# Expert stage of an attention-and-experts kernel: the subtraction that makes the low f16 parts of the gated values, on GpSimd in place of VectorE

## The chip, the cores and the metric

The kernel runs on one core of a Trainium2 chip. The metric is the device time of one execution, in microseconds. A core has TensorE (PE, matmuls), VectorE (DVE), ScalarE (ACT) and GpSimd (POOL), each with an instruction queue of its own, and SyncE (SP), which issues the DMAs. They meet at semaphores.

## What is computed

```python
xn = _layernorm(x, axis=-1)
x = x + attn(xn, gamma, w_qkv, w_out, pm_k, pm_v) + ffn(xn, w_q, keys, expert_down, expert_up, norm_w)

# ffn, with x of (2, 2048, 256), H = 8 heads, K = 8 picks, 4096 experts
sim1, sim2 = ...                              # scores of two halves of a key
fi, fs = ...                                  # the 8 best experts of each head
wd, wu = expert_down[fi], expert_up[fi]
hidden = gelu(einsum('btd,bthkd->bthk', xn, wd), approximate=False) * relu(fs)
out = einsum('bthk,bthkd->btd', hidden, wu)
```

Attention is windowed (128 queries, 16 extra keys) and fills the first half of the run. The change lies in the second half, the experts.

## The kernel before

The 4096 tokens are 16 blocks (`NI`) of 256 tokens, each of two windows (`W`) of 128. A first loop does attention and the choice of experts for every block, and leaves a table of expert numbers and weights in memory. The second part, the **expert stage**, goes over the 16 blocks again. It gathers nothing: it computes all 4096 experts for every token as dense matmuls and multiplies with a gate that is zero except for the 64 chosen experts.

One block of the expert stage runs as follows.

1. **Down phase.** TensorE makes the product with `expert_down` in 16 steps (`ND2`) of two groups of 128 experts, in PSUM tiles `dps`. To keep f32 accuracy, every operand is split in a high and a low f16 part, and `split3` (L301 to L303) takes three matmuls for one product: low x high, high x low, high x high. ScalarE applies gelu and writes the tile `g`, a view of `early` (L1377).
2. **Gate and up phase**, in 16 pieces (`NP`) of 8 tokens of each half window, 512 elements per partition. For a piece `n`, TensorE makes the gate in PSUM tile `cps` from two one-hot matrices (`c_piece`, L1593, 16 matmuls); VectorE multiplies it into `g` (`times_c`, L1512); ScalarE rounds the result to f16, the high part `tok_h` (L1388); VectorE subtracts, `tok_l` = `g` - `tok_h`, the low part (`low`, L1520). Pieces 0 to 7 are window 0, 8 to 15 are window 1.
3. **Up matmuls** (`up`): 32 groups of 3 matmuls per window, from `tok_h`, `tok_l` and the split `expert_up` (`upw_h`, `upw_l`) into `ups`. They go in eights of 4 groups between the gate pieces: while pieces 0 to 7 of block `i` are made, TensorE does window 1 of block `i - 1`; while pieces 8 to 15 are made, window 0 of block `i`. So before the first up group of window 0 TensorE waits until all eight `tok_l` pieces of that window are there:

```python
if c0 == 0:
    pe.wait_ge(tok_lo, NP * i + 8 * w + 8)
```

The order on TensorE is written out by hand: gate piece `n + 1`, then the up groups of turn `n`. Gate piece `n` waits for `mul_done` of piece `n - 3`, since there are three `cps` tiles.

VectorE also builds the one-hot matrices, in four **units** of 32 picks per block. A unit has four steps: `left` (L1478), `onehot` (L1486), and `right` twice (L1495). All of them are `tensor_tensor` on two f16 or bf16 operands in SBUF. The first three units are built during the down phase; the steps of the fourth stand behind `times_c` of pieces 0, 2, 4 and 6. (In block 0 two units are built ahead, unit 2 at pieces 1 to 4, unit 3 at pieces 5 to 8. Units 2 and 3 lie in the memory of the rows of `expert_up`, called `rows`, so `left` of unit 2 waits for `up_lo`, until GpSimd has read the last of them.) `finish` (L1530) adds a window of `ups` to the output.

GpSimd has, before, only a preparation in this stage: 16 times a scaling of `rows` (L1352) and 16 times the subtraction for `upw_l` (L1356), all in block 0. In the 15 blocks after it GpSimd has nothing to do.

Of the kernel before, what the change touches and what calls it, by code (L numbers as in the profile page):

```python
# [23 lines left out]
ALU = mybir.AluOpType  # L24
# [19 lines left out]
def attention_experts(nc, x, gamma, w_qkv, w_out, pm_k, pm_v, w_q, keys, expert_down, expert_up, norm_w, out):  # L44
    B, S, D = x.shape
    HEADS, PM, DH = pm_k.shape
    EH, NK, _, DK = keys.shape
    INNER = HEADS * DH
    NEXP = expert_down.shape[0]
    KD = D // P  # L50
    NI = B * S // BLK
# [16 lines left out]
    with ExitStack() as whole:  # L68
        def sem(name):
            return whole.enter_context(nc.semaphore(name))  # L70
# [49 lines left out]
        with ExitStack() as ctx:  # L120
            def sb(name, shape, dt):
                return ctx.enter_context(nc.sbuf_tensor(name, shape, dt))

            def ps(name, shape, dt=F32):
# [146 lines left out]
                       ("pm3", "D"), ("wo0", "D")])  # L271
            NU = len(USES)
            UI = {name: n for n, (name, _) in enumerate(USES)}
            NA = sum(e == "A" for _, e in USES)
            ND = NU - NA
            assert NU % 2 == 0
# [932 lines left out]
        with ExitStack() as ctx:  # L1209
# [9 lines left out]
            NP = BLK // 2 // PC  # L1219
# [6 lines left out]
            g = early[:].rearrange("p (w c t) -> p w c t", w=W, t=P)  # L1226
            tok_h = [sb(f"tok_h{w}", [P, LO, P], F16) for w in range(W)]
            tok_l = [sb(f"tok_l{w}", [P, LO, P], F16) for w in range(W)]
# [58 lines left out]
            tok_hi = sem("tok_hi")  # L1287
            tok_lo = sem("tok_lo")
            up_done = [sem(f"up_done{w}") for w in range(W)]
# [6 lines left out]
            def tok_piece(a, n):  # L1296

                w, t0 = n // 8, (n % 8) * 2 * PC
                b = g[:, w] if a is g else a[w][:]
                return b[:, :, t0:t0 + 2 * PC]  # L1300
# [37 lines left out]
            def _(pool):  # L1338
# [15 lines left out]
                for m in range(ND2):  # L1354
# [3 lines left out]
                                       in1=upw_h[:, 2 * m:2 * m + 2].rearrange("p c d -> p (c d)"),  # L1358
                                       op=ALU.subtract).then_inc(up_lo, 1)

            @block.scalar
            def _(act):
                act.preload_act_table(ACT.Gelu)

                act.wait_ge(x_scale, 4)
                for u in range(NT):
                    k, c0 = u % KD, 4 * (u // KD)
                    act.wait_ge(dt_ps, u + 1)
                    act.activation(wd_h[:, c0:c0 + 4, k], turn[u % len(turn)].rearrange("p (c e) -> p c e", c=4),
                                   ACT.Copy, scale=nrm_d[:, k:k + 1]).then_inc(dt_hi, 1)  # L1370

                def body(i, first):
                    for m in range(ND2):
                        act.wait_ge(down_done, ND2 * i + m + 1)
                        if m == 0 and not first:
                            act.wait_ge(tok_lo, NP * i)
                        act.activation(g[:, :, 2 * m:2 * m + 2].rearrange("p w c t -> p c w t"),  # L1377
                                       dps[m % 2][:].rearrange("p c (w t) -> p c w t", w=W),
                                       ACT.Gelu, scale=undo_d[:]).then_inc(gelu_done, 1)
                        if first:  # L1380
                            act.wait_ge(up_scaled, m + 1)
                            act.activation(upw_h[:, 2 * m:2 * m + 2].rearrange("p c d -> p (c d)"),
                                           rows[:, 2 * D * m:2 * D * (m + 1)], ACT.Copy).then_inc(up_hi, 1)
                    for n in range(NP):
                        act.wait_ge(mul_done, NP * i + n + 1)
                        if n % 8 == 0 and not first:
                            act.wait_ge(up_done[n // 8], i)
                        act.activation(tok_piece(tok_h, n), tok_piece(g, n), ACT.Copy).then_inc(tok_hi, 1)  # L1388

                body(0, True)  # L1390
                with act.Fori(1, NI) as i:
                    body(i, False)

            @block.vector
            def _(dve):
                dve.tensor_reduce(out=xcol[:, 0:2], in_=am[:].rearrange("p (i t) -> p t i", t=2), axis=AX.X,
                                  op=ALU.max).then_inc(x_col, 1)
# [32 lines left out]
                for u in range(NT):  # L1430
# [5 lines left out]
                                             in1=wd_h[:, c0:c0 + 4, k], op0=ALU.mult,  # L1436
# [6 lines left out]
                def prepare(i, first):  # L1443

                    b = 2 * i
                    dve.wait_ge(d_tb, 16 * W * i + 16 * W)
                    if not first:
                        dve.wait_ge(u_ready, NUN * i)
                    for a in range(2):
                        last = dve.tensor_copy(ids[:, a], tb[:, :, a].unsqueeze(3).broadcast_to([P, W, NC, 2]))  # L1450
                    last.then_inc(p_ids, 1)
                    wt = tb[:, :, 2]
                    dve.tensor_copy(part[:, 0], wt).then_inc(p_step, 1)
                    dve.wait_ge(p_step, b + 1)
                    dve.tensor_tensor(out=part[:, 1], in0=wt, in1=part[:, 0], op=ALU.subtract).then_inc(p_step, 1)
                    dve.wait_ge(p_step, b + 2)
                    for half in range(2):
                        for s in range(2):
                            last = dve.tensor_scalar(out=wpart[:, :, :, s, half],
                                                     in0=part[:, s].unsqueeze(3).broadcast_to([P, W, NC, 2]),  # L1460
                                                     scalar1=hmask[:, half:half + 1], scalar2=None, op0=ALU.mult)
                    last.then_inc(p_w, 1)
# [43 lines left out]
                def times_c(i, n):  # L1506

                    if n == 0:
                        dve.wait_ge(gelu_done, ND2 * i + ND2)
                    dve.wait_ge(c_done, NP * i + n + 1)  # L1510
                    gv = tok_piece(g, n)
                    dve.scalar_tensor_tensor(out=gv, in0=cps[n % 3][:].rearrange("p e q c -> p c (e q)"), scalar=g_s[:],  # L1512
                                             in1=gv, op0=ALU.mult, op1=ALU.mult).then_inc(mul_done, 1)

                def low(i, n, first):

                    dve.wait_ge(tok_hi, NP * i + n + 1)
                    if n % 8 == 0 and not first:
                        dve.wait_ge(up_done[n // 8], i)
                    dve.tensor_tensor(out=tok_piece(tok_l, n), in0=tok_piece(g, n), in1=tok_piece(tok_h, n),  # L1520
                                      op=ALU.subtract).then_inc(tok_lo, 1)

                def finish(i, w, first):
                    dve.wait_ge(d_yb[w], 16 * i + 16)
                    if not first:
                        dve.wait_ge(st_out[w], 16 * i)
                    else:
                        dve.wait_ge(x_undo, 2)
                    dve.wait_ge(up_done[w], i + 1)
                    dve.scalar_tensor_tensor(out=res[:, w], in0=ups[w][:, 0:D], scalar=unscale[:, bass.ds(W * i + w, 1)],  # L1530
                                             in1=yb[:, w], op0=ALU.mult, op1=ALU.add).then_inc(add_done[w], 1)

                def body(i, first):
                    prepare(i, first)
                    early_units = 2 if first else 3
                    for u in range(early_units):
                        for step in build(i, u, first):
                            step()
                    steps = {}
                    for u in range(early_units, NUN):  # L1540
                        for m, step in enumerate(build(i, u, first)):
                            steps[2 * m if not first else 4 * u - 7 + m] = step
                    for n in range(NP):
                        if n == 8:
                            low(i, 7, first)
                        times_c(i, n)
                        if n in steps:
                            steps[n]()
                        if n > 0 and n != 8:
                            low(i, n - 1, first)  # L1550
                        if n == 9 and not first:
                            finish(i - 1, 1, isinstance(i, int) and i == 1)
                    low(i, NP - 1, first)
                    finish(i, 0, first)

                body(0, True)
                body(1, False)
                with dve.Fori(2, NI) as i:
                    body(i, False)
# [100 lines left out]
```

## Time and profile before

| | |
|---|---|
| time, median of 3 runs | 1801.17 us (1800.94 to 1801.49) |
| time of the profiled execution | 1802.19 us |
| its span in the profile | 1800.4 us |
| busy: PE, DVE, ACT, POOL | 1676.4, 1449.3, 869.6, 125.9 us |
| mean granted TensorE clock | 0.981 of full speed |

The span is the stretch from the first to the last instruction that the profiler recorded; 1.8 us of the profiled execution lie around it. A matmul's recorded duration contains the time in the array, and matmuls overlap: one of 256 columns is recorded with 0.27 us, but the next starts 0.11 us later. For TensorE, then, distances between starts are to be read, not durations. Instructions of VectorE overlap their neighbours a little as well (a `times_c` is recorded with 0.75 us and followed after 0.66 us).

### The profile page before, as it was taken

What the parts mean: (1) busy time and instruction counts of PE and PEld (TensorE: products, weight loads), DVE (VectorE), ACT (ScalarE), POOL (GpSimd) and SP (SyncE); (2) the same over time, 40 slices, a digit from 0 to 9 for tenths busy, and PEclk for the clock granted to TensorE, in tenths of its full rate; (3) what the DMA queues carried; (4) which work ended last, traced back from release to release, by engine and by line L of the source; (5) the groups of instructions that cost most, each with busy time, mean ns of one, the idle gap of its engine ahead of it and who ended that gap; (6) DMA issues with size and microseconds to landing.
All of it is one profiled execution on the core that took longest, in us unless ns stands there. A gap on an engine that the chain in (4) does not pass through costs nothing. (4 is left out here: it accounts for less than half of the span.)

```text
span 1800.4 us, 45937 instructions
## 1 busy us (share of the span) xinstructions
PE 1676.4 (93%) x16962; PEld 1411.2 (78%) x16962; DVE 1449.3 (80%) x4582; ACT 869.6 (48%) x2190; POOL 125.9 (7%) x240
## 2 busy tenths in 40 slices
PE   6899999999999999999946699999999999999999
PEld 5677777777777777777745588889888888898888
DVE  5487877887877787877885888888898888888896
ACT  2755556655556655556616244444444434444442
POOL 1000000000000000000009000000000000000000
PEclk9999999999999999999968799999999999999999
DMA  5011110011110011100500000000000000000000
GB/s 191 11 33 40 37 39 25 18 37 39 37 37 18 28 37 39 37 32 19 220 27 11 7 24 17 14 14 22 22 22 22 22 20 18 11 16 22 22 22 12
DMA packets 47253, 60.41 MB, mean 34 GB/s; under 512 B 5744, under 2 KB 38512, under 8 KB 46704
## 3 DMA queue, kind: packets, MB, share of 16 engines
q1 hardware_dynamic: 47216, 59.92, 10.2%
q8 instruction: 23, 0.38, 0.1%
q14 instruction: 14, 0.11, 0.0%
HBM read 43.98 MB, written 15.93 MB: 33 GB/s over the span
## 5 line engine op out<-in xcount | busy, mean ns | idle before, releaser
L1388 ACT ACTIVATE tok_h<-early 128x512 f16<-128x512 f32 x256 | 161.3, 630 | 307.2 <-DVE early L1512 306.8
L301 PE MATMUL ups<-upw_h,tok_l 128*128 128x256 f16 x1024 | 280.5, 274 | 20.9 <-DVE tok_l L1520 20.9
L302 PE MATMUL ups<-upw_l,tok_h 128*128 128x256 f16 x1024 | 280.2, 274 | 0.0
L303 PE MATMUL ups<-upw_h,tok_h 128*128 128x256 f16 x1024 | 280.2, 274 | 0.0
L302 PE MATMUL dps<-zb,wd_h 128*128 128x256 f16 x1024 | 279.1, 273 | 0.0
L301 PE MATMUL dps<-zb,wd_l 128*128 128x256 f16 x1024 | 279.1, 273 | 0.0
L303 PE MATMUL dps<-zb,wd_h 128*128 128x256 f16 x1024 | 279.1, 273 | 0.0
L1377 ACT ACTIVATE early<-dps,undo_d 128x512 f32<-128x512 f32 x256 | 176.0, 687 | 179.8 <-PE dps L303 178.4
L1512 DVE SCALAR_TENSOR_TENSOR early<-cps,g_s,early 128x512 f32<-128x512 f32 x256 | 189.5, 746 | 82.0 <-ACT early L1377 50.6
L532 ACT ACTIVATE prob<-sim,negmax 128x144 f32<-128x144 f32 x512 | 188.7, 391 | 38.4 <-DVE negmax L841 38.4
L1520 DVE TENSOR_TENSOR tok_l<-early,tok_h 128x512 f16<-128x512 f32 x256 | 174.6, 682 | 3.6
L301 PE MATMUL aux<-zhl,wqkv_l 128*128 128x256 f16 x512 | 140.7, 275 | 5.6 <-DVE wqkv_l L651 4.8
L302 PE MATMUL aux<-zhl,wqkv_h 128*128 128x256 f16 x512 | 140.6, 275 | 0.0
L303 PE MATMUL aux<-zhl,wqkv_h 128*128 128x256 f16 x512 | 140.6, 275 | 0.0
L1137 PE MATMUL pvb<-v,probT 128*128 128x64 f32 x1024 | 127.6, 268 | 0.0
L301 PEld LDWEIGHTS ups<-upw_h,tok_l 128*128 128x128 f16 x1024 | 100.6, 98 | 32.1 <-DVE tok_l L1520 22.8
L1137 PEld LDWEIGHTS pvb<-v,probT 128*128 128x128 f32 x1024 | 124.2, 192 | 0.0
L841 DVE TENSOR_REDUCE negmax<-sim 128x4 f32<-128x576 f32 x128 | 95.2, 754 | 33.6 <-PE sim L1106 31.8
L532 ACT ACTIVATION_READ_ACCUMULATOR prob<-sim,negmax 128x1 f32 x512 | 111.2, 217 | 0.0
L303 PEld LDWEIGHTS ups<-upw_h,tok_h 128*128 128x128 f16 x1024 | 100.6, 98 | 12.1
L301 PEld LDWEIGHTS dps<-zb,wd_l 128*128 128x128 f16 x1024 | 100.2, 98 | 11.7
L302 PEld LDWEIGHTS dps<-zb,wd_h 128*128 128x128 f16 x1024 | 100.2, 98 | 11.6
(216 smaller groups left out, 3742.1 us busy)
## 6 DMA issues: line engine op xcount, KB each, us to landing
xin<-in_L_attn_x SPq DMA_DIRECT2D x17, 256.0 KB, 3.6
z_scratch<-zhl SPq DMA_DIRECT2D x16, 256.0 KB, 2.0
share<-in_L_ffn_expert_down SPq DMA_DIRECT2D x16, 256.0 KB, 2.8
share<-in_L_ffn_expert_up SPq DMA_DIRECT2D x16, 256.0 KB, 3.0
xres<-in_L_attn_x SPq DMA_DIRECT2D x16, 256.0 KB, 2.7
out<-y SPq DMA_DIRECT2D x32, 128.0 KB, 1.7
early<-in_L_ffn_expert_down SPq DMA_DIRECT2D x1, 4096.0 KB, 12.5
rows<-in_L_ffn_expert_up SPq DMA_DIRECT2D x1, 4096.0 KB, 22.9
```

The costliest lines, as they stand in the source:

```text
L301: pe.matmul(outp, wl, xh, start=first, stop=False)
L302: pe.matmul(outp, wh, xl, start=False, stop=False)
L303: return pe.matmul(outp, wh, xh, start=False, stop=last)
L532: last = act.activation(prob[n // 2 % 2][:, slot, :], sim[n % 2][:, par, j * KJ:(j + 1) * KJ], ACT.Exp, bias=negmax[:, n, par, j:j + 1], s ...
L841: dve.tensor_reduce(out=negmax[:, n], in_=sim[n % 2][:, :, 0:2 * KJ].rearrange("p e (j k) -> p e j k", k=KJ), axis=AX.X, op=ALU.max, negat ...
L1137: pe.matmul(pvb[:, slot * DH:(slot + 1) * DH], probT[n % 2][:, hh], v[:, n // 4, head * DH:(head + 1) * DH], start=(slot == 0), stop=False)
L1377: act.activation(g[:, :, 2 * m:2 * m + 2].rearrange("p w c t -> p c w t"), dps[m % 2][:].rearrange("p c (w t) -> p c w t", w=W), ACT.Gelu, ...
L1388: act.activation(tok_piece(tok_h, n), tok_piece(g, n), ACT.Copy).then_inc(tok_hi, 1)
L1512: dve.scalar_tensor_tensor(out=gv, in0=cps[n % 3][:].rearrange("p e q c -> p c (e q)"), scalar=g_s[:], in1=gv, op0=ALU.mult, op1=ALU.mult) ...
L1520: dve.tensor_tensor(out=tok_piece(tok_l, n), in0=tok_piece(g, n), in1=tok_piece(tok_h, n), op=ALU.subtract).then_inc(tok_lo, 1)
```

## The change

The `low` subtraction, 16 times per block and 256 times in all, is issued by GpSimd in place of VectorE. Its operands, its output and the three semaphores around it (`tok_hi` of ScalarE's rounding, `up_done` of the window's last reader, `tok_lo` for those who wait) stay. On VectorE the instruction stood one piece late: `low(n - 1)` behind `times_c(n)` and its unit step. On GpSimd the 16 stand in a row.

```diff
@@ gpsimd, behind the upw_l subtractions
+                def low(i, n, first):
+                    pool.wait_ge(tok_hi, NP * i + n + 1)
+                    if n % 8 == 0 and not first:
+                        pool.wait_ge(up_done[n // 8], i)
+                    pool.tensor_tensor(out=tok_piece(tok_l, n), in0=tok_piece(g, n), in1=tok_piece(tok_h, n),
+                                       op=ALU.subtract).then_inc(tok_lo, 1)
+                for n in range(NP):
+                    low(0, n, True)
+                with pool.Fori(1, NI) as i:
+                    for n in range(NP):
+                        low(i, n, False)
@@ vector
-                def low(i, n, first):
-                    dve.wait_ge(tok_hi, NP * i + n + 1)
-                    if n % 8 == 0 and not first:
-                        dve.wait_ge(up_done[n // 8], i)
-                    dve.tensor_tensor(out=tok_piece(tok_l, n), in0=tok_piece(g, n), in1=tok_piece(tok_h, n),
-                                      op=ALU.subtract).then_inc(tok_lo, 1)
...
                     for n in range(NP):
-                        if n == 8:
-                            low(i, 7, first)
                         times_c(i, n)
                         if n in steps:
                             steps[n]()
-                        if n > 0 and n != 8:
-                            low(i, n - 1, first)
                         if n == 9 and not first:
                             finish(i - 1, 1, isinstance(i, int) and i == 1)
-                    low(i, NP - 1, first)
                     finish(i, 0, first)
```

VectorE's order at pieces 0 to 8 of block 1, before. The tile `units` is the memory of the fourth unit's one-hot matrices, and `early` is `g`.

```order
L1512 SCALAR_TENSOR_TENSOR early<-cps,g_s,early 128x32x16
L1478 TENSOR_TENSOR units<-ids,iota 128x4096
L1512 SCALAR_TENSOR_TENSOR early<-cps,g_s,early 128x32x16
L1520 TENSOR_TENSOR tok_l<-early,tok_h 128x32x16
L1512 SCALAR_TENSOR_TENSOR early<-cps,g_s,early 128x32x16
L1486 TENSOR_TENSOR onehot<-ids,iota 128x1024
L1520 TENSOR_TENSOR tok_l<-early,tok_h 128x32x16
L1512 SCALAR_TENSOR_TENSOR early<-cps,g_s,early 128x32x16
L1520 TENSOR_TENSOR tok_l<-early,tok_h 128x32x16
L1512 SCALAR_TENSOR_TENSOR early<-cps,g_s,early 128x32x16
L1495 TENSOR_TENSOR units<-onehot,wpart 128x2048
```

The same place on VectorE in the changed kernel, whose line numbers are 14 higher there (L1526 is `times_c`, L1492, L1500 and L1509 are the unit steps).

```order
L1526 SCALAR_TENSOR_TENSOR early<-cps,g_s,early 128x32x16
L1492 TENSOR_TENSOR units<-ids,iota 128x4096
L1526 SCALAR_TENSOR_TENSOR early<-cps,g_s,early 128x32x16 x2
L1500 TENSOR_TENSOR onehot<-ids,iota 128x1024
L1526 SCALAR_TENSOR_TENSOR early<-cps,g_s,early 128x32x16 x2
L1509 TENSOR_TENSOR units<-onehot,wpart 128x2048
L1526 SCALAR_TENSOR_TENSOR early<-cps,g_s,early 128x32x16 x2
L1509 TENSOR_TENSOR units<-onehot,wpart 128x2048
L1526 SCALAR_TENSOR_TENSOR early<-cps,g_s,early 128x32x16 x3
```

Between the multiplications only the four unit steps are left. On GpSimd the subtractions of block 0 stand behind those of `upw_l`, and those of the later blocks in a loop, with a register instruction (for the semaphore values) between two of them.

```order
L1352 TENSOR_SCALAR rows<-rows,up_s 128x512 x16
L1356 TENSOR_TENSOR upw_l<-rows,upw_h 128x512 x16
L1366 TENSOR_TENSOR tok_l<-early,tok_h 128x32x16 x16
L1371 UNCONDITIONAL_BRANCH
L1371 ISA
L1366 TENSOR_TENSOR tok_l<-early,tok_h 128x32x16
L1363 REGISTER_ALU
```

## Rows read from the trace of the kernel before

**Rows 1.** The page: the span, and busy time of each engine.

```profile
span 1800.4 us, 45937 instructions
PE 1676.4 (93%) x16962; PEld 1411.2 (78%) x16962; DVE 1449.3 (80%) x4582; ACT 869.6 (48%) x2190; POOL 125.9 (7%) x240
```

**Rows 2.** Windows: stretch, its length, busy us of each engine, clock, DMA share, GB/s.

```profile
1200.00:1400.00 200.00, 195.26 (x2513) 177.56 (x2510) 178.15 (x232) 82.72 (x126) 0.00 (x0) 1.00 0.07 20
```

**Rows 3.** Waits from 1000 to 1780 us: us in total, times, longest us.

```profile
DVE early L1512 <- ACT early L1377: 46.5, 15, 3.3
...
PE ups L301 <- DVE tok_l L1520: 20.9, 16, 3.2
```

**Rows 4.** Timeline of TensorE in one block: start us, us, instruction.

```profile
1213.67 0.63 PE L1593 MATMUL cps<-units 128*128 128x64 f16 x16
1215.48 0.28 PE L301 MATMUL ups<-upw_h,tok_l 128*128 128x256 f16 x1 [1.19 <-DVE tok_l L1520]
...
1223.91 0.63 PE L1593 MATMUL cps<-units 128*128 128x64 f16 x16
1224.38 0.27 PE L301 MATMUL ups<-upw_h,tok_l 128*128 128x256 f16 x1
...
1225.69 0.63 PE L1593 MATMUL cps<-units 128*128 128x64 f16 x16
```

**Rows 5.** Timeline of VectorE in the same block.

```profile
1200.00 0.75 DVE L1512 SCALAR_TENSOR_TENSOR early<-cps,g_s,early 128x512 f32<-128x512 f32 x1 [3.06 <-ACT early L1377]
1200.67 2.28 DVE L1478 TENSOR_TENSOR units<-ids,iota 128x4096 bf16<-128x4096 bf16 x1
1202.86 0.75 DVE L1512 SCALAR_TENSOR_TENSOR early<-cps,g_s,early 128x512 f32<-128x512 f32 x1
...
1211.57 1.21 DVE L1495 TENSOR_TENSOR units<-onehot,wpart 128x2048 f16<-128x2048 f16 x1
...
1226.36 0.75 DVE L1512 SCALAR_TENSOR_TENSOR early<-cps,g_s,early 128x512 f32<-128x512 f32 x1 [0.42 <-PE cps L1593]
```

**Rows 6.** Timeline of ScalarE in the same block.

```profile
1200.78 0.63 ACT L1388 ACTIVATE tok_h<-early 128x512 f16<-128x512 f32 x1 [0.91 <-DVE early L1512]
```

**Rows 7.** The page's groups: busy us, mean ns, idle time before.

```profile
L1520 DVE TENSOR_TENSOR tok_l<-early,tok_h 128x512 f16<-128x512 f32 x256 | 174.6, 682 | 3.6
```

**Rows 8.** Single lines: duration in ns as min/median/max, first and last start.

```profile
L412 POOL TENSOR_TENSOR rr<-mv,eps x17: 196/197/197, 5.0 to 888.4; 128x2 f32<-128x2 f32 x17
L434 POOL TENSOR_TENSOR probpm<-prob,one x64: 399/401/402, 61.4 to 901.9; 128x128 f32<-128x128 f32 x64
L1352 POOL TENSOR_SCALAR rows<-rows,up_s x16: 1559/1575/3901, 943.0 to 972.6; 128x512 f32<-128x512 f32 x16
L1356 POOL TENSOR_TENSOR upw_l<-rows,upw_h x16: 1156/1160/1162, 974.1 to 990.7; 128x512 f16<-128x512 f32 x16
L1486 DVE TENSOR_TENSOR onehot<-ids,iota x64: 677/682/687, 960.4 to 1763.0; 128x1024 f16<-128x1024 bf16 x64
```

**Rows 9.** Timeline of GpSimd and VectorE while both work, 958 to 966 us.

```profile
958.55 3.90 POOL L1352 TENSOR_SCALAR rows<-rows,up_s 128x512 f32<-128x512 f32 x1
961.13 1.51 DVE L1495 TENSOR_TENSOR right<-onehot,wpart 128x2048 f16<-128x2048 f16 x1
962.43 2.71 POOL L1352 TENSOR_SCALAR rows<-rows,up_s 128x512 f32<-128x512 f32 x1
963.71 2.69 DVE L1478 TENSOR_TENSOR left<-ids,iota 128x4096 bf16<-128x4096 bf16 x1
```

**Rows 10.** Timelines of VectorE and TensorE in block 0.

```profile
973.85 1.41 DVE L1512 SCALAR_TENSOR_TENSOR early<-cps,g_s,early 128x512 f32<-128x512 f32 x2 [4.16 <-ACT early L1377]
991.93 2.29 DVE L1478 TENSOR_TENSOR units<-ids,iota 128x4096 bf16<-128x4096 bf16 x1 [16.68 <-POOL upw_l L1356]
1005.66 1.04 PE L1593 MATMUL cps<-units 128*128 128x64 f16 x16 [2.36 <-DVE early L1512]
1009.86 0.40 PE L301 MATMUL ups<-upw_h,tok_l 128*128 128x256 f16 x1 [3.16 <-DVE tok_l L1520]
```

## The prediction

> **What bounds the kernel now.** I read the page first, for what is busy at all. TensorE is at 93% of the span, VectorE at 80%, GpSimd at 7% [rows 1]. That is an average over two halves, so the windows come next: in the expert stage, from 1200 to 1400 us, TensorE is busy 195.26 of 200 us at full clock, VectorE 178.15, GpSimd not at all [rows 2]. TensorE sets the pace, and a change on VectorE is worth what TensorE waits for VectorE. The list of waits says how much: TensorE waits 16 times, once per block, before the first up group of window 0, for `tok_l`, 20.9 us in all [rows 3]. VectorE's own wait, 15 times about 3.1 us for gelu, shows that outside the pieces it has time to spare [rows 3].
>
> The timelines show one block. Gate piece 9 starts at 1213.67 us. Later a gate piece is followed by its up groups after 0.47 us (1223.91 to 1224.38), and a whole turn takes 1.78 us (1223.91 to 1225.69) [rows 4]. So the up groups could have started at 1213.67 + 0.47 = 1214.14 us, and start at 1215.48: a loss of **1.34 us per block** (the view says 1.19 idle, since the last gate matmul's tail is counted as busy). In block 0 the same place costs 3.16 us [rows 4, 10].
>
> Why late: with the first `times_c` of the block at T = 0 (1200.00 us), VectorE must do eight `times_c` (0.66 each), four unit steps (`left` takes 2.19, from 0.67 to 2.86; `onehot` 0.60, each `right` 1.13) and eight subtractions (0.60 each) [rows 5, 7]. That is more than 14.14 us together with the wait for the last ScalarE rounding.
>
> **What the change removes.** 256 subtractions of 0.682 us, 174.6 us of VectorE [rows 7]. Nearly all of it lay beside TensorE's work. On the path lay the stretch T = 0 to 14.14 of each block.
>
> **What it adds.** 256 subtractions on GpSimd, whose queue is empty there. The nearest row is L1356: the same operation, types and 512 elements, alone 1.16 us, contiguous [rows 8]. The new operand is in 32 runs of 16 elements. L434 reads 8 such runs, 128 elements, in 0.401 us. From L412 (2 elements, 0.197) and L1356 a line of 1.89 ns per element gives 0.435 for 128, so runs look free [rows 8]. I take **1.16 us**. Ends: 1.02 (0.197 + 510 x 1.62 ns, the slope from L412 to L434) and 1.56 (L1352, the dearest 512-element form [rows 8]). Register instructions between them I cost at nothing: they precede the wait and are cheap beside it.
>
> **What the two engines do to each other.** The trace has one stretch of it, block 0, where GpSimd's scalings ran beside VectorE's unit building. Alone a scaling takes 1.56 us; there it took 3.90 and 2.71, 3.24 and 2.70 (four in a row, 958.55 to 971.03) [rows 8, 9]. VectorE's `right` took 1.51 there against 1.21, `left` 2.69 against 2.28 [rows 5, 9]. The pattern is regular: a VectorE step that came 0.3 to 0.4 us long starts at 961.13 or 963.71, and the scaling ends 1.0 us after that extra (961.43 + 1.0 = 962.4; 964.11 + 1.0 = 965.1). I read it so: a two-operand SBUF step of VectorE shuts out GpSimd's reading; GpSimd reads its operand in about 0.4 us between two such steps, VectorE waits for that, and the rest of GpSimd's 1.56 us disturbs nobody. `times_c` has only one operand in SBUF, and beside GpSimd two of them took the usual 1.41 us at 973.85, with L1356 at most 1.162 [rows 8, 10]: no contention. The subtraction reads twice as much, so it holds the reading for 0.8 us (estimate, twice 0.4) of its 1.16.
>
> **The new chain in one block.** ScalarE's rounding starts 0.78 us behind the start of `times_c` and takes 0.63 [rows 5, 6], so `tok_h` n is there 1.41 us after `times_c` n starts. Piece by piece:
> - `low` 0 is ready at 1.45, is shut out by `left` to 2.95, ends at 4.1.
> - `times_c` 1 and 2 start at 2.86 and 3.52. `onehot` holds 4.18 to 4.86, `low` 1 reads from then, ends at 6.0. `low` 2 reads 6.0 to 6.8; the first `right` waits for it and runs 6.8 to 8.0.
> - `low` 3 reads 8.0 to 8.8 and ends at 9.15, `low` 4 at 10.3. The second `right`, due at 9.66, runs 9.93 to 11.14, and `low` 5 ends at 12.3.
> - `low` 6 ends at 13.4. `times_c` 7 starts at 11.1, its rounding is there at 12.5, `low` 7 ends at **14.5**.
>
> TensorE wants it at 14.14 and so waits about 0.35 in place of 1.34 us. Gain 0.99 per block, in 15 blocks **14.9 us**. GpSimd, no longer VectorE, is what is late: VectorE alone would allow 12.5 + 1.16 = 13.7.
>
> Block 0: `left` of unit 2 starts at 991.93 as before (GpSimd's last `upw_l` releases it) [rows 10]. From there the same rules, with seven more unit steps and eight subtractions, end `low` 7 at 1008.0, against 1009.86: **1.9 us**. TensorE itself would be ready earlier, since gate piece 9 (1005.66) waits for `times_c` 6, which loses five subtractions ahead of it.
>
> The rest costs nothing. In pieces 8 to 15 the turn is 1.78 us and GpSimd needs 1.16, so it catches up. The last subtraction must precede gelu of the next block: gate piece 15 starts at 1225.69, `times_c` at 1226.36, rounding ends at 1227.77, `low` 15 at 1229.0; gelu starts two up turns and a down step later, about 1230.1. If that cover went, the second `dps` tile gives another 1.3 us. At the very end the last up groups wait for `low` 15 some 0.2 us more, once.
>
> Sum: -14.9 - 1.9 + 0.2 = -16.6 us. The profiled span would be 1783.8, and the median of the runs (1.0 us below the profiled time of 1802.2) 1801.2 - 16.6 = **1784.6 us**.
>
> **The rivals.** A measurement of this kernel can tell about 0.2%, 3.6 us, from no change.
>
> *TensorE fully bound.* If GpSimd's reading is shorter, or the subtraction takes 1.1 us or less, `low` 7 comes before 14.14. Then 15 x 1.34 = 20.1 and up to 4 in block 0 go: 1777. For it: VectorE allows 13.7. Against: it needs 0.35 us from GpSimd.
>
> *The lock holds for the whole instruction.* Then VectorE's steps wait 1.16 and not 0.8 us, each collision costs 0.3 to 0.4 more, `low` 7 ends at 15.4, and TensorE waits 1.25 us: gain 0.1 per block, 1.4 in all, block 0 nothing. 1799.8, no change. Against: VectorE waited only 0.3 to 0.4 of the 1.56 us [rows 9]. The Trainium skill, "SBUF — State Buffer", section "Who interferes with whom", states exactly this rule: the loser of the shared port pair is blocked for the whole instruction of the other. By that page the result is this case; rows 9 agree as to who collides, and not as to how long VectorE is held.
>
> *GpSimd becomes the bound, and slower.* The runs of 16 or the loop's register instructions may cost after all. Seven subtractions stand in series behind `low` 0, so 0.1 us each is 0.7 per block. The point of balance is (14.9 + 1.9) / (15 x 7 + 8), about 0.15 us: a subtraction of 1.31. At 1.36, halfway to L1352, TensorE waits 1.75 us, 0.4 more than now: 15 x 0.4 = +6, 1807. At 1.56 it waits 3.1: +27 and block 0, 1829. For it: GpSimd is 1.7 times slower (1.16 against 0.682), and no row has 32 runs with a strided f16 output. Against: L434.
>
> **How the numbers follow.** Forecast, a part of the wait gone (1779 to 1796): 0.52. TensorE fully bound: 0.12. Whole-instruction lock, no change: 0.14. Slower: 0.22, of which about half lies under 1808. Faster by over 0.2% is 0.64, within it 0.14, slower 0.22. The range goes from 1777, the full gain, to 1808, the slower case at 1.36 us.
>
> **What would show it.** Waits of TensorE for `tok_l`: 16 times, from 20.9 down to about 4 us of idle, releaser now GpSimd. The subtraction on GpSimd: 1.16 us at the least, over 2 where it meets a unit step. VectorE busy 175 us less. The first up group of window 0 starts about 0.8 us behind the start of gate piece 9, in place of 1.81. `right` and `left` at pieces 0 to 6 up to 0.8 longer. The forecast is wrong if the least duration of the subtraction is over 1.3 us, or if GpSimd at pieces 0 to 7 is idle while TensorE waits.

## The result, and the profile after

The changed kernel takes 1787.44 us (median of 6 runs, 1786.72 to 1788.14), the kernel before in the same session 1801.05 (1800.09 to 1801.49). The ratio is 0.9925, interval 0.9912 to 0.9938: 13.6 us or 0.75% faster. Forecast were 16.6 us less, 1784.6.

The page, its span and busy times, against [rows 1]:

```profile
span 1785.8 us, 46208 instructions
PE 1676.0 (94%) x16962; PEld 1410.9 (79%) x16962; DVE 1318.9 (74%) x4326; ACT 868.7 (49%) x2190; POOL 475.7 (27%) x496
```

TensorE's work is the same, VectorE has 130 us less and GpSimd 350 us more. (VectorE lost 174.6 us of subtractions, but they overlapped their neighbours and came every 0.60 us, which makes 154; and its unit steps are recorded 21 us longer in all now. They are held back by GpSimd's subtractions, as shown below, and the record begins when a step is issued, not when it gets to run.) The same instruction costs 350.0 us on GpSimd against 174.6, and all but a little of it is hidden. The page's group, and the windows view from 1200 to 1400 us, against [rows 7] and [rows 2]:

```profile
L1366 POOL TENSOR_TENSOR tok_l<-early,tok_h 128x512 f16<-128x512 f32 x256 | 350.0, 1381 | 431.1 <-ACT tok_h L1402 428.7
```

```profile
1200.00:1400.00 200.00, 198.93 (x2569) 180.96 (x2567) 145.49 (x170) 84.95 (x130) 87.63 (x66) 1.00 0.07 20
```

TensorE is busy 198.93 of 200 us in place of 195.26. The list of waits from 1000 to 1780 us says where that came from, against [rows 3]:

```profile
PE ups L301 <- POOL tok_l L1366: 7.0, 16, 3.0
```

TensorE's 16 waits for `tok_l` fell from 20.9 to 7.0 us of idle. The longest, 3.0 us, is still that of block 0. GpSimd now ends them, and VectorE waits for TensorE's gate pieces (129.7 us in this stretch).

One block in the timelines, with T = 0 at 1196.05 us. TensorE's gate piece 9 and first up group:

```profile
1209.72 0.63 PE L1594 MATMUL cps<-units 128*128 128x64 f16 x16
1210.62 0.28 PE L301 MATMUL ups<-upw_h,tok_l 128*128 128x256 f16 x1 [0.27 <-POOL tok_l L1366]
```

With 0.47 us for the piece, the up group could have started at 1210.19 and started at 1210.62: a loss of **0.43 us** where there was 1.34 [rows 4]. VectorE's unit steps in that block (`left`, `right`, `right`):

```profile
1196.72 2.28 DVE L1492 TENSOR_TENSOR units<-ids,iota 128x4096 bf16<-128x4096 bf16 x1
1202.17 1.95 DVE L1509 TENSOR_TENSOR units<-onehot,wpart 128x2048 f16<-128x2048 f16 x1
1205.73 1.60 DVE L1509 TENSOR_TENSOR units<-onehot,wpart 128x2048 f16<-128x2048 f16 x1
```

And GpSimd's subtractions 0, 3 and 5, and the last two before the up group, 6 and 7:

```profile
1197.55 2.46 POOL L1366 TENSOR_TENSOR tok_l<-early,tok_h 128x512 f16<-128x512 f32 x1 [23.24 <-ACT tok_h L1402]
1203.00 2.14 POOL L1366 TENSOR_TENSOR tok_l<-early,tok_h 128x512 f16<-128x512 f32 x1
1206.21 2.13 POOL L1366 TENSOR_TENSOR tok_l<-early,tok_h 128x512 f16<-128x512 f32 x1
1208.30 2.27 POOL L1366 TENSOR_TENSOR tok_l<-early,tok_h 128x512 f16<-128x512 f32 x2
```

These rows show how the two engines shut each other out, with a unit step's own time (2.28 or 1.21 us before) taken off its recorded end. `left` ends at 1199.00, and subtraction 0, issued at 1197.55, ends at 1200.01, 1.01 us later. It had waited for the whole of `left`, and then took 0.14 us less than its usual 1.15. In the other direction, the first `right` is recorded with 1.95 us where it takes 1.21, so it began at 1202.91. Subtraction 3 starts at 1203.00, so number 2 ended at about 1203.03: VectorE was held until 0.12 us before its end. The second `right` began at 1205.73 + 1.60 - 1.21 = 1206.12, and number 4 ended about 0.12 us later. So VectorE comes in 0.12 to 0.13 us before a subtraction's end, where the forecast had 0.36 us (1.16 less 0.8), and a subtraction that was shut out ends 1.01 us after VectorE's step, where the forecast had its whole length. The Trainium skill's page "SBUF — State Buffer", section "Who interferes with whom", has it that whoever holds the shared ports (the port, in what follows) holds them for the whole instruction. These rows agree with that to within 0.14 us at either end; the scalings of [rows 9] do not.

### The profile page after: what moved, and what is told of

Its sections match the earlier page's. It is cut to its first block and busy times, and to the rows that moved or that the text cites. A ratio compares the mean times of both kernels' runs of the same rounds, so it can differ in the third digit from the quotient of the medians.

```text
span 1785.8 us, 46208 instructions
## 1 busy us (share of the span) xinstructions
PE 1676.0 (94%) x16962; PEld 1410.9 (79%) x16962; DVE 1318.9 (74%) x4326; ACT 868.7 (49%) x2190; POOL 475.7 (27%) x496
## 5 line engine op out<-in xcount | busy, mean ns | idle before, releaser
L1366 POOL TENSOR_TENSOR tok_l<-early,tok_h 128x512 f16<-128x512 f32 x256 | 350.0, 1381 | 431.1 <-ACT tok_h L1402 428.7
L1526 DVE SCALAR_TENSOR_TENSOR early<-cps,g_s,early 128x512 f32<-128x512 f32 x256 | 189.1, 748 | 176.8 <-PE cps L1594 129.7
L434 POOL TENSOR_TENSOR probpm<-prob,one 128x128 f32<-128x128 f32 x64 | 25.6, 399 | 763.8 <-ACT prob L532 763.8
L301 PEld LDWEIGHTS ups<-upw_h,tok_l 128*128 128x128 f16 x1024 | 100.5, 98 | 18.5 <-POOL tok_l L1366 9.3
```

Source lines behind the costliest of these rows:

```text
L301: pe.matmul(outp, wl, xh, start=first, stop=False)
L1366: pool.tensor_tensor(out=tok_piece(tok_l, n), in0=tok_piece(g, n), in1=tok_piece(tok_h, n), op=ALU.subtract).then_inc(tok_lo, 1)
```

## The experiments

Each is compared with the kernel before on the same chip. "Stage" is the distance from the first to the last `finish` in the profile, blocks 1 to 15 and the tail: 771.6 us before, 758.1 in the change. It leaves out what lies ahead of it, which differed by up to 2 us between programs that are the same there (see the end).

**Only pieces 0 to 7 on GpSimd.** The other eight stay on VectorE, with a semaphore of their own.

```diff
...
-                for n in range(NP):
+                for n in ON_POOL:          # 0 to 7; VectorE makes ON_DVE, 8 to 15, counted in tok_lv
...
```

> Only the subtractions of pieces 0 to 7 on GpSimd, those of 8 to 15 back on VectorE. Theory (what counts is the chain in pieces 0 to 7): the whole gain stays, ratio to before 0.992, about 1787.4 us, TensorE idle before the first up group 0.27 us per block. Rival (the gain comes from taking 175 us of load off VectorE, wherever): about half of it, 1794.

Measured: 1787.63 us, ratio 0.9925 (0.9911 to 0.9938), stage 758.0. TensorE's wait is that of the change:

```profile
PE ups L301 <- POOL tok_l L1371: 7.0, 16, 2.9
```

Half the move brings all of it.

**Only pieces 8 to 15 on GpSimd.** The same edit with the two halves exchanged.

> Only the subtractions of pieces 8 to 15 on GpSimd, those of 0 to 7 on VectorE. Theory: no gain, 1801 within 1 us, TensorE idle 1.19 us per block as before. Rival (VectorE's load as such): about half of the gain, 1794.

Measured: 1801.54 us, ratio 1.0000 (0.9991 to 1.0009), stage 771.9. The wait is that of before, ended by VectorE:

```profile
PE ups L301 <- DVE tok_l L1541: 19.7, 15, 3.2
```

128 subtractions, 87 us by their records, left VectorE, and nothing came of it. The rival that VectorE's load as such counts is out. The idle line of the kernel before, in the same stretch up to 1770 us, is 19.7 as well.

**Piece 7 alone back on VectorE.** The diff is against the change, cut, with the waits written out with their values.

```diff
...
-                for n in range(NP):
+                for n in ON_POOL:          # all but 7
@@ vector
+                        if n == 8:
+                            low(i, 7, first)
@@ tensor, ahead of the up groups of window 0 (for window 1: 15 and 1)
-                        pe.wait_ge(tok_lo, NP * i + 8)
+                        pe.wait_ge(tok_lo, 15 * i + 7)
+                        pe.wait_ge(tok_lv, i + 1)
...
```

> All subtractions on GpSimd but that of piece 7, which VectorE makes. Theory (eight in a row on GpSimd are too late by 0.42 us): number 6 ends on GpSimd at T = 13.4, number 7 on VectorE at the latest at 14.0 (held to 13.3 by number 6, then 0.68), TensorE wants it at 14.14; the wait is gone, 15 x 0.42 = 6.3 us, 1781. Rival (ScalarE's rounding or TensorE's own gate piece is what is late): no change against the change, 1787.

Measured: 1780.37 us (1779.95 to 1780.78), ratio 0.9884 (0.9869 to 0.9899), stage 751.6, 6.5 less than in the change. From block 1 on TensorE waits for no subtraction (one 0.4 us of a weight load apart). The last GpSimd subtraction of window 0 and VectorE's own:

```profile
1206.40 1.14 POOL L1371 TENSOR_TENSOR tok_l<-early,tok_h 128x512 f16<-128x512 f32 x1
```

```profile
1206.78 1.31 DVE L1541 TENSOR_TENSOR tok_l<-early,tok_h 128x512 f16<-128x512 f32 x1 [0.69 <-ACT tok_h L1408]
```

VectorE's takes 1.31 in place of 0.68: held for 0.63, to 1207.41, again 0.13 us before the end of GpSimd's (1207.54). With T = 0 at 1194.14 it ends at 13.95, ahead of 14.14, as expected to 0.1 us.

**The fourth unit built ahead, subtractions on GpSimd.**

```diff
-                    early_units = 2 if first else 3
+                    early_units = 2 if first else 4
```

> The change, and the fourth unit built ahead of the pieces with the other three (blocks 1 to 15), so that no two-operand step of VectorE meets a subtraction on GpSimd. Theory (0.42 us remain because of collisions): every subtraction takes 1.15 us, none over 1.3; the first times_c starts 2.4 us later, and number 7 still ends at about 13.5; the wait is gone, 1781. Rival (eight subtractions in series are too many even alone): a wait remains, 1785 or more.

Measured: 1783.92 us, ratio 0.9901 (0.9886 to 0.9917), stage 752.6. The collisions are gone in blocks 1 to 15, and so is TensorE's wait in them; what is left is block 0's:

```profile
PE ups L301 <- POOL tok_l L1366: 3.0, 1, 3.0
```

The stage is 1.0 us longer than with piece 7 on VectorE. The first `times_c` is late, and gate piece 3 waits for it. In the block looked at, piece 3 starts 1.85 us behind piece 2 (1198.78 to 1200.63), for a turn of 1.78, and the list of waits has the weight loads of `cps` waiting for VectorE:

```profile
PEld cps L1594 <- DVE early L1526: 6.1, 15, 2.2
```

If each of 15 blocks loses these 0.07 us, that is the 1.0 us. Why the first `times_c` is late here, and not with the same unit order and the subtractions on VectorE (next experiment, 1.78 us at the same place), was not looked into. The other 2 us against the expected 1781 lie ahead of the stage: GpSimd's first scaling starts at 944.35, in the change at 942.27, though both programs are the same until then.

**The fourth unit built ahead, subtractions on VectorE.** The same one-line edit in the kernel before.

> The kernel before, subtractions on VectorE, with the fourth unit built ahead of the pieces (blocks 1 to 15). Theory (before, VectorE was late in pieces 0 to 7, by 1.34 us, since 5 us of unit steps and 5 us of subtractions stood there together): either of the two taken out is enough; the wait is gone, 15 x 1.34 = 20 us, 1781. Rival (the first times_c comes 2.4 us later and VectorE never catches up): 1790 or more.

Measured: 1781.6 us, ratio 0.9887 (0.9872 to 0.9902), stage 751.3. Without GpSimd 20.3 us go from the stage. TensorE's wait, ended by VectorE, is left in block 0 only:

```profile
PE ups L301 <- DVE tok_l L1520: 3.2, 1, 3.2
```

So what cost time before was that unit steps and subtractions stood together on VectorE in the same eight pieces.

**Piece 3 twice on GpSimd**, in blocks 1 to 15 (`again` is a new semaphore).

```diff
+                    if n in (3,) and not first:
+                        pool.tensor_tensor(out=tok_piece(tok_l, n), in0=tok_piece(g, n), in1=tok_piece(tok_h, n),
+                                           op=ALU.subtract).then_inc(again, 1)
+                        pool.wait_ge(again, i)
```

> The change, with the subtraction of piece 3 done twice on GpSimd in blocks 1 to 15. Theory (GpSimd's chain is the bound in pieces 0 to 7): 1.15 us more per block, 15 x 1.2 = 18 us, 1805. Rival (GpSimd has slack there, and the rest of the wait has another cause): under 5 us.

Measured: 1806.21 us, ratio 1.0025 (1.0016 to 1.0035), stage 776.6, 18.5 more than in the change. The idle line, up to 1770 us, where the change has 7.0:

```profile
PE ups L301 <- POOL tok_l L1371: 23.8, 15, 3.0
```

One subtraction more per block is 1.23 us, its whole 1.15 and a little more (the edit also adds a wait on GpSimd), all of it on TensorE's path: GpSimd's row of eight is the bound there, with no slack.

**Piece 11 twice.** The same with `n in (11,)`.

> The same with piece 11. Theory (in pieces 8 to 15 GpSimd needs 1.15 of 1.78 us per turn, is idle 0.6 and catches up): no change against the change, 1787.4. Rival (anything later on GpSimd counts): up to 18 us more.

Measured: 1788.44 us, ratio 0.9926 (0.9913 to 0.9940), stage 758.2 against 758.1, wait 7.0 us as in the change. In pieces 8 to 15 a whole subtraction more is free.

**A copy in place of the subtraction.** The kernel leaves out the low part; it serves only to see how long a copy holds the port. GpSimd's loop is written out besides, which takes the register instructions from between.

```diff
-                    pool.tensor_tensor(out=tok_piece(tok_l, n), in0=tok_piece(g, n), in1=tok_piece(tok_h, n),
-                                       op=ALU.subtract).then_inc(tok_lo, 1)
+                    pool.tensor_copy(tok_piece(tok_l, n), tok_piece(g, n)).then_inc(tok_lo, 1)
...
-                with pool.Fori(1, NI) as i:
+                for i in range(1, NI):
```

> The change, with a plain copy of g in place of the subtraction on GpSimd (the low part is not computed: tok_l holds g), in a written-out loop. One SBUF operand in place of two. If GpSimd holds the port only while it reads, VectorE's right steps at pieces 4 and 6 are held for 0.3 to 0.4 us, as beside the scalings. If it holds it for its whole instruction, they are held for nearly the copy's whole duration, as they are for 1.0 of 1.15 us in the change.

One run, 1777.35 us, stage 751.3. The copy takes 0.61 us, and in blocks 1 to 15 TensorE does not wait for it. The `right` steps at pieces 4 and 6, on which the expectation rests, tell nothing: they take 1.22 us, so they met no copy that was under way. But in block 0 two copies stand ready ahead of `left`. VectorE's timeline and GpSimd's:

```profile
991.36 3.22 DVE L1491 TENSOR_TENSOR units<-ids,iota 128x4096 bf16<-128x4096 bf16 x1 [16.67 <-POOL upw_l L1356]
```

```profile
991.27 1.17 POOL L1366 CAST tok_l<-early 128x512 f16<-128x512 f32 x2
```

`left` began at 991.36 + 3.22 - 2.28 = 992.30, 0.14 us before the second copy's end. A one-operand copy, too, holds VectorE nearly to its end. In block 0 the first up group starts 14.6 us behind the last `upw_l` subtraction, against 17.93 in the change: there the length of GpSimd's instructions counts.

**Block 0: GpSimd's first subtraction held back.**

```diff
                 def low(i, n, first):
+                    if first and n == 0:
+                        pool.wait_ge(mul_done, 3)
```

> The change, with GpSimd's first subtraction of block 0 held back until three times_c are done. Theory (in block 0 the first two subtractions stand ready and hold the port for 2.04 us, so left of unit 2 is recorded with 4.32 us, and all of VectorE's steps behind it come late): left takes 2.28 us again, and the first up group of block 0 starts 0.5 to 2 us earlier, counted from GpSimd's last upw_l subtraction (17.96 us in the change, 18.0 before). The later blocks stay. In the whole time this is 1 to 2 us, hardly to be told. Rival (TensorE or the number of subtractions bounds block 0): the distance stays at 18.0.

Measured: 1789.61 us, ratio 0.9930 (0.9917 to 0.9944), stage 758.2. `left` takes 2.29 us again, but the first up group of block 0 starts later and not earlier, and TensorE is idle 6.1 us for GpSimd there, against 3.0. Counted from GpSimd's last `upw_l` subtraction (its group starts at 974.54 and lasts 17.81 us, so 992.35), the up group starts at 1011.15, 18.8 us on. In the change it is 973.38 + 17.80 = 991.18 to 1009.11, 17.93 us; before, 991.89 to 1009.86, 17.97. My theory for block 0 was wrong: the 2.04 us in which `left` is held are not lost, for in them GpSimd does work that it must do anyway.

The timelines of this run show what happens in their place. A `right` of VectorE, and GpSimd's subtractions 1 and 2:

```profile
996.51 1.51 DVE L1511 TENSOR_TENSOR units<-onehot,wpart 128x2048 f16<-128x2048 f16 x1
```

```profile
996.90 2.13 POOL L1368 TENSOR_TENSOR tok_l<-early,tok_h 128x512 f16<-128x512 f32 x1
999.00 2.12 POOL L1368 TENSOR_TENSOR tok_l<-early,tok_h 128x512 f16<-128x512 f32 x1
```

From 995.41 us on GpSimd always has its next subtraction ready, and yet each unit step of VectorE gets in between two of them: this `right` ran from 996.81 to 998.02, subtraction 1 ended 1.01 us later, at 999.03, the next `right` ran from 998.90, and so on to the last. VectorE stands for 0.88 us between two such steps, and one more unit step than in the change gets in ahead of subtraction 7. Worked out from `onehot`'s end at 995.93: 1.01 for subtraction 0, six pairs of a step and a subtraction (steps of 7.8 us in all, and 0.88 for each subtraction) and 1.11 for the last give 995.93 + 1.01 + 7.8 + 5.3 + 1.11 = 1011.1, where the up group starts. So in this run the port is the bound of block 0 from there on. In the change it is not alone: GpSimd is idle 0.40 us ahead of each of subtractions 4 to 7, for ScalarE's rounding, and so for VectorE.

**Piece 7 on VectorE, and the same wait in block 0.**

> The subtraction of piece 7 on VectorE and, in block 0, the same wait. Theory: the two add up, TensorE is bound in blocks 1 to 15 and block 0 is shorter: 1779, against 1780.4 with piece 7 alone. Rival (block 0 gains nothing): 1780.4.

Measured: 1781.00 us, ratio 0.9885 (0.9870 to 0.9900), against 1780.37 and 0.9884 for piece 7 alone: the rival's time. The stage is the same, 751.6. Block 0 is a little shorter, 17.2 us from the last `upw_l` subtraction to the first up group, against 17.6 with piece 7 alone; in the whole time that can't be told. The change with piece 7 on VectorE takes 20.9 us less than before and some 7 less than the change. It can't be told from this version, nor from the kernel before with its fourth unit built ahead (0.9887).

## Why the prediction was right, and where it was off

**TensorE loses 1.34 us per block to VectorE in pieces 0 to 7.** Right. Taking the unit steps away gives 20.3 us in the stage, taking the subtractions away (with piece 7 given back) 20.0, where 15 x 1.34 is 20.1.

**The change leaves 0.35 us, GpSimd being late.** 0.43 measured: the last subtraction ends at T = 14.52 where 14.5 was forecast, and the up group starts 0.05 us behind it. The gain per block is 0.91 where 0.99 was forecast, in 15 blocks 13.7 us; the stage shrank by 13.5. The chain was right in kind: the doubled piece 3 cost what it should in a row without slack.

**The subtraction costs 1.16 us, and strided runs are free.** Right: 1.137 at the least, 1.152 in the median. The source for it is the single-line view:

```profile
L1366 POOL TENSOR_TENSOR tok_l<-early,tok_h x256: 1137/1152/2752, 991.1 to 1771.1; 128x512 f16<-128x512 f32 x128
```

**A subtraction holds the port for the first 0.8 us, and VectorE is let in 0.36 us before its end.** The hold was nearly right in size, 0.88 us between two unit steps, but not in kind. I had taken it from the scalings, which held VectorE for 0.3 to 0.4 of 1.56 us [rows 9], and doubled it for two operands. A subtraction lets VectorE in only 0.12 to 0.13 us before its end, and a copy with one operand, which by this reasoning should have let go early, only 0.14. That the end came out right all the same is luck: a subtraction that was shut out ends 1.01 us after VectorE's step and not 1.16, and in a row the subtractions follow each other after 1.11 us, not 1.16. Both give back what the later release costs.

**The rival of the whole-instruction lock** had the mechanism right and the price wrong. It put the wait at 1.25 us, since it added the longer hold to instructions of 1.16 us, with no overlap at their ends. With the measured starts the lock gives 0.43. The prediction gave it a chance of 0.14 because of [rows 9], which show another instruction.

**Block 0 gains 1.9 us.** Wrong: 17.97 us before, 17.93 after. This step of the sum failed. It has `left` start as before, whereas it is held for 2.04 us by the first two subtractions. VectorE's and GpSimd's timelines:

```profile
991.22 4.32 DVE L1492 TENSOR_TENSOR units<-ids,iota 128x4096 bf16<-128x4096 bf16 x1 [16.66 <-POOL upw_l L1356]
```

```profile
991.15 2.24 POOL L1366 TENSOR_TENSOR tok_l<-early,tok_h 128x512 f16<-128x512 f32 x2
```

Ahead of `times_c` of piece 7 VectorE lost six subtractions, 6 x 0.60 = 3.6 us, but its unit steps were held for 3.5 (2.04, 0.57 and three times 0.29). So it came to that piece no earlier (14.7 us behind the issue of `left`, 14.8 before), and TensorE's wait in block 0 went only from 3.2 to 3.0 us; that is also why all its waits together are 7.0 us and not the 4 that the prediction named as a sign. Holding GpSimd back does not mend it, as its experiment shows, since VectorE's steps then stand ahead of the subtractions. The 1.9 us of block 0 and 1.2 us in the other blocks are, to 0.1, the 3.0 us between forecast and result.

**The rest costs nothing.** Right for pieces 8 to 15: with piece 11 doubled the stage is the same to 0.1 us. The 0.2 us at the very end no experiment tests.

**The slower rival** needed a subtraction of over 1.31 us; it is 1.15. How near it was shows in the doubled piece 3: one subtraction more per block, and the kernel is 0.25% slower than before.

## What to carry to other kernels

Before an instruction is moved to another engine, find the stretch in which the engine that sets the pace waits for it. Here 8 of 16 instances carried the whole gain and the other 8 none, and the total busy time said nothing. GpSimd is no free second VectorE: here its subtraction and a VectorE step with two SBUF operands shut each other out, so count both engines' port time together in that stretch, and if the receiver becomes late, give the last piece back (here one of 16, worth another 7 us). And ask first whether the other work in the stretch could stand elsewhere: building the fourth unit earlier, a one-line edit without GpSimd, gave more than the change.

## What the runs showed of the hardware that was not expected

- A `tensor_tensor` and a copy on GpSimd hold back a two-operand VectorE instruction until 0.12 to 0.14 us before their end, at 1.15 and at 0.61 us of length. A subtraction that VectorE's step has shut out ends 1.01 us after the step. The scalings (a `tensor_scalar` with a scalar from SBUF, 1.56 us) let it in about 1.0 us before their end [rows 9]. Why these differ, no run here tells.
- Which engine comes next when both wait is not settled. In block 0 of the change `left`, issued 0.07 us behind the first of two ready subtractions, was held for both, 2.04 us, and likewise for two copies, 0.94 us. But with GpSimd held back in block 0, and in blocks 1 to 15 of the change (subtractions 2 and 3), VectorE's step came in between two subtractions that were both ready, in the first with no register instruction between them and in the second with one. What decides it, no run here tells.
- The profile counts such a hold as the instruction's own time. A VectorE step of 1.21 us that is recorded with 1.95 is read here as one that began later and not as one that ran more slowly, since its start worked out so lies 0.12 to 0.14 us before the end of a GpSimd instruction each time, for holds from 0.29 to 2.04 us.
- Programs that are identical up to the expert stage reached it at different times: GpSimd's first scaling starts at 942.27 us in the change, at 942.95 before, at 943.40 and 944.35 in two of the experiments. Each is a single execution, and the runs of one program differ by as much as 1.9 us as well (1782.82 to 1784.72), so this need not come from the program. It is as large as some of the effects above, and its cause is open.
